# Counting steps from each range's first tile, first message chunk in halves, a shorter lead in the last additions

**Profiler page.** How to read it: one execution, slowest core, us unless ns; L and a number is a source line. 1 busy time by engine, 2 the same in 40 slices (tenths; PEclk the granted TensorE clock), 3 DMA queues, 4 the chain that set the end, 5 groups by cost and what they waited for, 6 DMA issues and landing times. The chain is left out here.

```text
span 1540.9 us, 26918 instructions
## 1 busy us (share of the span) xinstructions
PE 1433.7 (93%) x6104; PEld 795.5 (52%) x6115; DVE 933.2 (61%) x2457; ACT 508.4 (33%) x1039; POOL 431.7 (28%) x332
## 2 busy tenths in 40 slices
PE   7999899999999899999999469999999999999980
PEld 6989785444444466666566234444444444444430
DVE  7988724001110365566667567877777767667788
ACT  3011120000000355556556412324333534544411
POOL 0000003200000133332322356455365445533300
PEclk7999999999999999999999789999999999999995
DMA  4000234032121434433444245445445444543501
GB/s 143 0 0 0 78 130 152 35 122 73 71 88 38 155 107 123 126 127 116 123 140 133 71 138 161 146 141 159 133 136 147 139 117 144 152 129 111 173 1 67
DMA packets 96799, 167.28 MB, mean 109 GB/s; under 512 B 36399, under 2 KB 36650, under 8 KB 96686
## 3 DMA queue, kind: packets, MB, share of 16 engines
q1 hardware_dynamic: 50989, 90.27, 17.3%
q0 software_dynamic: 45696, 75.84, 17.2%
HBM read 139.83 MB, written 26.07 MB: 108 GB/s over the span
## 5 line engine op out<-in xcount | busy, mean ns | idle before, releaser
L1376 PE MATMUL ps<-PR,S 125*128 125x512 f32 x1352 | 598.1, 603 | 34.9 <-issue 30.9
L1376 PEld LDWEIGHTS ps<-PR,S 125*128 125x128 f32 x1352 | 249.5, 191 | 344.4 <-issue 344.4
L1080 POOL DMA_INDIRECT X<-x_mid,IDX x160 | 293.3, 1833 | 60.8 <-issue 42.7
L1118 DVE TENSOR_TENSOR PR<-X,X 125x256 f32 x640 | 218.2, 422 | 86.1 <-PE ps L1377 76.3
L1118 DVE TENSOR_TENSOR PR<-X,shared_kept 125x256 f32 x640 | 219.6, 422 | 78.6 <-PE ps L1377 76.9
L662 DVE TENSOR_TENSOR RL<-H,RH 128x512 fp32r<-128x512 f32 x240 | 156.9, 685 | 101.6 <-ACT RH L398 84.1
L922 PE MATMUL ps<-W,shared_kept 128*128 x384 | 177.8, 596 | 1.1 <-ACT shared_kept L417 1.1
L655 DVE TENSOR_TENSOR AG<-ps,BB 128x512 f32<-128x512 f32 x40 | 27.6, 691 | 235.4 <-PE ps L872 235.1
L872 PE MATMUL ps<-W,shared_kept 128*128 128x512 f32 x320 | 142.5, 599 | 0.4 <-DVE AG L655 0.4
L872 PE MATMUL ps<-W,XT 128*128 128x512 f32 x320 | 140.6, 593 | 0.0
L791 PE MATMUL ps<-W 125*128 125x128 bf16 x1960 | 122.6, 221 | 0.0
(11 more groups left out here) (196 smaller groups left out, 1292.8 us busy)
## 6 DMA issues: line engine op xcount, KB each, us to landing
shared_kept<-in_edge_attr SPq DMA_DIRECT2D x10, 2000.0 KB
X<-in_edge_attr SPq DMA_DIRECT2D x9, 2000.0 KB
hidden<-H SPq DMA_DIRECT2D x40, 256.0 KB, 2.0
W<-in_Wl SPq DMA_DIRECT2D x8, 1024.0 KB, 5.8
W<-in_Wr SPq DMA_DIRECT2D x8, 1024.0 KB, 8.5
BB<-in_bl SPq DMA_DIRECT2D x28, 256.0 KB, 4.3
counts<-X SPq DMA_DIRECT2D x10, 640.0 KB, 3.0
X<-x_mid,IDX POOLq DMA_INDIRECT x160, 7.3
```

The lines of the kernel that those rows point to most:

```text
L1080: nc.gpsimd.indirect_dma_start(out=X1[half][0:EP, j, :], out_offset=None, in_=dram["x_mid"], in_offset=bass.IndirectOffsetOnAxis(ap=IDX[0: ...
L1118: ins = nc.vector.tensor_tensor(PR[c % 2][0:EP, :, j * EXT:(j + 1) * EXT], X1[half][0:EP, :, bass.ds(off[j], EXT)], X2[half][0:EP, :, bass ...
L1376: nc.tensor.matmul(bank, onehot, PR[c % 2][0:EP, j, :], start=False, stop=True, skip_group_check=True)
```

**Old kernel.**

| | before |
|---|---|
| median of 3 runs | 1545.31 us (1541.1 to 1549.48) |
| the profiled execution: time, span | 1542.67 us, 1540.9 us |
| TensorE matmul busy | 1433.7 us (93% of the span) |
| VectorE busy | 933.2 us (61%) |
| ScalarE busy | 508.4 us (33%) |
| GpSimd busy | 431.7 us (28%) |
| mean granted TensorE clock | 0.966 |

**Reference program.**

```python
# inputs: dst = sort((1250 * uniform**2).astype(int32)), src random
def _L0_gnn_ref(x, gate_W, gate_b, Wl, bl, Wr, edge_index):    # 4 experts, top 2, 2 layers each
    gates = softmax(x @ gate_W + gate_b); top_v, top_i = top_k(gates, 2)
    def sage_conv(h, W_l, b_l, W_r):
        aggr = segment_sum(h[src], dst) * inv_deg
        return aggr @ W_l + b_l + h @ W_r
    ...    # relu after each layer; sum of the chosen experts' outputs times top_v
def _L1_gnn_ref(x_nodes, x_edges, path_coeffs, src, dst, path_indices):    # 64 paths, 16 segments of 32
    x1, x2 = x_nodes[src].reshape(-1, 16, 32), x_edges.reshape(-1, 16, 32)
    contrib = path_coeffs[None, :, None] * x1[:, i1, :] * x2[:, i2, :]
    edge_out = zeros.at[:, i3, :].add(contrib)
    return zeros.at[dst].add(edge_out)
x = layernorm(x + L0(x)); x = layernorm(x + L1(x, edge_attr))
```

**Patch.** The counting steps of a range begin at its first tile, not at a multiple of 4; 4 padding columns behind the last tile match nothing. First tile and number of steps are worked out from the flags of the 160 tiles, not of 40 blocks. The copy of the flags is made after the counting, the windows of the message groups and their flags after the first layer's tiles 3 and 7. In the message stage group 0's gathers take their indices from `src` directly, the upper 4 tiles first; its first products are made for the upper and then the lower 4 tiles, ahead of the loop, and TensorE begins at the upper half. At the end the first half of the nodes is 8 paths ahead of the second, not 16.

```diff
-        first_and_end(bp3, NB, NT, blocks[:, 0, :], blocks[:, 1, :])
-        first_and_end(gp3.rearrange("p w g -> p g w"), NT, NG, keep["windows"][:, :, 0], keep["windows"][:, :, 1])
+        first_and_end(cnt, ET, NT, firsts, ends, asc, q, m1, m2, wide)
+        step(nc.vector.tensor_tensor(ends, ends, firsts, ALU.subtract))
+        step(nc.vector.tensor_scalar(s4, asc[:, 0:NB].unsqueeze(1).broadcast_to([1, NT, NB]), float(BLK), None, ALU.mult))
+        step(nc.vector.tensor_tensor(s4, ends.unsqueeze(2).broadcast_to([1, NT, NB]), s4, ALU.is_gt))
+        step(nc.vector.tensor_reduce(ends, s4, AX.X, ALU.add))
+        nc.vector.tensor_copy(blocks[:, 0, :], firsts)
+        step(nc.vector.tensor_copy(blocks[:, 1, :], ends))
...
-            with dve.Fori(lo, hi) as b:
+            with dve.Fori(0, steps) as b:
                 at = dve.snap(done, min_val=0, max_val=NT * NB)
+                dve.reg_mov(tile, b * BLK)
+                dve.reg_add(tile, tile, lo)
+                first = dve.snap(tile, min_val=0, max_val=ET - 1)
                 for j in range(BLK):
                     dve.wait_ge(oh_free, at * BLK + j + 1)
-                    nc.vector.tensor_scalar(ohs[0:EP, j, :], iota16[0:EP, :], srcF[:, bass.ds(b * BLK + j, 1)], None, ALU.is_equal)
+                    nc.vector.tensor_scalar(ohs[0:EP, j, :], iota16[0:EP, :], srcF[:, bass.ds(first + j, 1)], None, ALU.is_equal)
...
+            if n == 3:
+                groups_windows()
+            if n == 7:
+                flags()
...
-        gather(0, 0)
+        for j in [*range(G // 2, G), *range(G // 2)]:
+            nc.gpsimd.indirect_dma_start(out=X1[0][0:EP, j, :], out_offset=None, in_=dram["x_mid"],
+                                         in_offset=bass.IndirectOffsetOnAxis(ap=keep["src"][0:EP, j:j + 1], axis=0)).then_inc(head_loaded if j >= G // 2 else x1_loaded[0], 16)
...
+        off = load_paths(0)
+        dve.wait_ge(head_loaded, 16 * (G // 2))
+        dve.wait_ge(x2_loaded[0], 16 * G)
+        multiply(0, 0, off, slice(G // 2, G)).then_inc(head_ready, 1)
+        dve.wait_ge(x1_loaded[0], 16 * (G // 2))
+        multiply(0, 0, off, slice(0, G // 2)).then_inc(products_ready, 1)
...
+                if (half, c) == (0, 0) and not isinstance(turn, int):
+                    with dve.If(turn > 0):
+                        off = load_paths(0)
+                        chunk()
+                        dve.sem_inc(waited_v, 1)
...
-            add(0, 0, j)
+            if j % 2:
+                add(0, j // 2)
...
-        for c in range(NC - 1):
-            dve.wait_ge(stored, (NG - 1) * NC + c + 2)
-            for j in range(PC):
-                add(1, c, j)
-                add(0, c + 1, j)
+        for n in range(PATHS - LEAD):
+            add(1, n)
+            if (n + LEAD) % PC == 0:
+                dve.wait_ge(stored, (NG - 1) * NC + (n + LEAD) // PC + 1)
+            add(0, n + LEAD)
...
+                if late and 0 in tiles:
+                    pe.wait_ge(products_ready, (g + 2) * NC + c + 1)
+                    pe.sem_inc(waited_t, 1)
...
+                if half == 0 and c == 0:
+                    pe.wait_ge(head_ready, 1)
+                    with pe.If(turn > 0):
+                        pe.wait_ge(products_ready, (g + 2) * NC + c + 1)
+                        pe.sem_inc(waited_t, 1)
```

More of the change, by code:

```diff
@@ L27 @@
 BLK = 4
-NB = ET // BLK
+NB = (ET + BLK - 1) // BLK
+TAIL = BLK
 G = 8
@@ L119, in experts_stage @@
     dst = wbytes.bitcast(I32)[0:EP, rest:rest + ET]
-    srcF = wbytes[0:EP, rest + ET:rest + 2 * ET]
+    srcF = wbytes[0:EP, rest + ET:rest + 2 * ET + TAIL]
     iota32 = AGX[:, 0, :].bitcast(I32)
@@ L461, in vector_program @@
         dve.wait_ge(idx_loaded, 48)
-        nc.vector.tensor_copy(srcF, keep["src"][:, :])
+        nc.vector.tensor_copy(srcF[:, 0:ET], keep["src"][:, :])
+        nc.vector.memset(srcF[:, ET:], 0.0)
+        nc.vector.memset(keep["dstF"][:, ET:], -1.0)
         nc.vector.tensor_scalar(keep["path"][:, :], keep["path"][:, :], EXT, None, ALU.mult)
-        step(nc.vector.tensor_scalar(keep["dstF"][:, :], dst, -1.0, float(NP), ALU.max, ALU.min))
+        step(nc.vector.tensor_scalar(keep["dstF"][:, 0:ET], dst, -1.0, float(NP), ALU.max, ALU.min))
         for w in range(NT + 1):
-            last = nc.vector.tensor_scalar(ge[:, w, :], keep["dstF"][:, :], float(w * P), None, ALU.is_ge)
+            last = nc.vector.tensor_scalar(ge[:, w, :], keep["dstF"][:, 0:ET], float(w * P), None, ALU.is_ge)
         step(last)
@@ L477, in vector_program, with first_and_end @@
         dve.sem_inc(counts_read, 1)
[L478 to L492, removed]
+        wide = AGX[0:1, :, :].rearrange("p k n -> p (k n)")[:, NP + NT * ET:NP + 2 * NT * ET]
+        asc, q = scratch_row[:, 0:ET], scratch_row[:, ET:2 * ET]
+        m1, m2 = scratch_row[:, 2 * ET:2 * ET + 20], scratch_row[:, 2 * ET + 20:2 * ET + 40]
+        firsts, ends = scratch_row[:, 2 * ET + 40:2 * ET + 40 + NT], scratch_row[:, 2 * ET + 60:2 * ET + 60 + NT]
+        s4 = scratch_row[:, 4 * ET + 60:4 * ET + 60 + NT * NB].rearrange("p (w b) -> p w b", w=NT)
+        step(nc.vector.tensor_copy(asc, iota32[0:1, 0:ET]))
+        def first_and_end(flags, size, n, lo, hi, asc, q, m1, m2, wide):
+            s = wide[:, 0:n * size].rearrange("p (n s) -> p n s", n=n)
+            r = m1[:, 0:n]
+            step(nc.vector.tensor_scalar(q[:, 0:size], asc[:, 0:size], -1.0, 200.0, ALU.mult, ALU.add))
             step(nc.vector.tensor_tensor(s, flags, q[:, 0:size].unsqueeze(1).broadcast_to([1, n, size]), ALU.mult))
             step(nc.vector.tensor_reduce(r, s, AX.X, ALU.max))
-            step(nc.vector.tensor_scalar(r, r, -1.0, 100.0, ALU.mult, ALU.add))
+            step(nc.vector.tensor_scalar(r, r, -1.0, 200.0, ALU.mult, ALU.add))
             step(nc.vector.tensor_scalar(r, r, float(size - 1), None, ALU.min))
@@ L503, in first_and_end, with groups_windows @@
             step(nc.vector.tensor_copy(hi, r))
-        first_and_end(bp3, NB, NT, blocks[:, 0, :], blocks[:, 1, :])
-        first_and_end(gp3.rearrange("p w g -> p g w"), NT, NG, keep["windows"][:, :, 0], keep["windows"][:, :, 1])
-        nc.vector.memset(m2, 0.0).then_inc(ranges_ready, 1)
+        first_and_end(cnt, ET, NT, firsts, ends, asc, q, m1, m2, wide)
[5 more added lines that the diff above has]
+        step(nc.vector.tensor_copy(blocks[:, 1, :], ends))
+        nc.vector.memset(m2, 0.0).then_inc(ranges_ready, 1)
+        def groups_windows():
+            row = INV[0:1, :]
+            gp3 = row[:, 0:NT * NG].rearrange("p (w g) -> p w g", w=NT)
+            step(nc.vector.tensor_reduce(gp3, keep["present"][:, :, :].rearrange("p w (g k) -> p w g k", k=G), AX.X, ALU.max))
+            step(nc.vector.tensor_scalar(row[:, 500:500 + NT], STEPS[0:1, 0:NT], 1.0 / P, None, ALU.mult))
+            first_and_end(gp3.rearrange("p w g -> p g w"), NT, NG, keep["windows"][:, :, 0], keep["windows"][:, :, 1], row[:, 500:500 + NT], row[:, 520:520 + NT], row[:, 540:540 + NG], row[:, 560:560 + NG], row[:, 600:600 + NT * NG])
         for i in range(len(SPANS)):
@@ L597, in lists @@
             step(nc.vector.tensor_scalar(EXPERT[:, 1, 0:SLOTS], experts, -1.0, NE - 1.0, ALU.mult, ALU.add))
-            flags()
             dve.sem_inc(entries_ready, 1)
@@ L615, in vector_program @@
         dve.sem_inc(oh_free, BLK)
-        done = dve.alloc_register("oh_blocks")
+        done, tile = dve.alloc_register("oh_blocks"), dve.alloc_register("oh_tile")
         dve.reg_mov(done, 0)
         with dve.Fori(0, NT) as w:
-            lo = dve.value_load(blocks[0:1, 0, bass.ds(w, 1)], min_val=0, max_val=NB - 1)
-            hi = dve.value_load(blocks[0:1, 1, bass.ds(w, 1)], min_val=1, max_val=NB)
-            with dve.Fori(lo, hi) as b:
+            lo = dve.value_load(blocks[0:1, 0, bass.ds(w, 1)], min_val=0, max_val=ET - 1)
+            steps = dve.value_load(blocks[0:1, 1, bass.ds(w, 1)], min_val=1, max_val=NB)
+            with dve.Fori(0, steps) as b:
                 at = dve.snap(done, min_val=0, max_val=NT * NB)
+                dve.reg_mov(tile, b * BLK)
+                dve.reg_add(tile, tile, lo)
+                first = dve.snap(tile, min_val=0, max_val=ET - 1)
                 for j in range(BLK):
                     dve.wait_ge(oh_free, at * BLK + j + 1)
-                    nc.vector.tensor_scalar(ohs[0:EP, j, :], iota16[0:EP, :], srcF[:, bass.ds(b * BLK + j, 1)], None, ALU.is_equal)
-                    nc.vector.tensor_scalar(ohd[0:EP, j, :], iota16[0:EP, bass.ds(w * P, P)], keep["dstF"][:, bass.ds(b * BLK + j, 1)], None, ALU.is_equal).then_inc(oh_ready, 1)
+                    nc.vector.tensor_scalar(ohs[0:EP, j, :], iota16[0:EP, :], srcF[:, bass.ds(first + j, 1)], None, ALU.is_equal)
+                    nc.vector.tensor_scalar(ohd[0:EP, j, :], iota16[0:EP, bass.ds(w * P, P)], keep["dstF"][:, bass.ds(first + j, 1)], None, ALU.is_equal).then_inc(oh_ready, 1)
                 dve.reg_add(done, done, 1)
```

(96 more changed lines are left out.)

**Effect.** Run time went down by 0.68%.

The kernel takes 1534.80 us (median of 4 runs, 1532.78 to 1535.84) against 1544.86 us before (median of 4, 1541.1 to 1549.48): a ratio of 0.9932, 95% interval 0.9903 to 0.9961. The profiled execution has a span of 1530.7 us, 10.2 us less than before. The stretches of the two traces add up to that. Each stretch begins where the one above it ends.

The account below looks back on a forecast made before the run. The prediction took TensorE to bound the kernel where the change acts, except at the message start and tail. Its terms, 7.5 + 6 + 0.4 - 1.3 = 12.6 us less, gave 1533 us, range 1525 to 1544.

Parts of the forecast that it names:

- Number of counting steps: Counting stage: steps beginning at each range's own first tile number about 46 instead of 49, 12 tiles less, saving 7.5 us.
- The search over all 160 tiles is hidden: Counting start: the longer search for first tiles ends while TensorE still works on the gate logits, costing nothing.
- Message start: Group 0's first chunks: last gather about 1.1 us sooner, second chunk near 900.5 instead of 906.35, 6 us less.
- Flags moved: Counting stage: moving the message groups' flags frees VectorE, but TensorE waited only 0.4 us there; 0.4 us less.
- Tail: End of kernel: a shorter lead moves VectorE's adds and removes none; about 0, against 0.3 us of new waits.
- Branches in the message loop: Message loop: the extra branches may take 1 us more.
- The other side: Counting steps, message loop: unhidden register steps and branches, no gather gain, 7 us lost; about 1554 us; slower given 0.07.

**Why the prediction was right, and where it was right by chance.**

The main cause is the counting stage: it takes 128.06 us instead of 138.03, and 10.0 us of the 10.1 us between the medians are there. With the counting part alone (and the moved flags) put into the kernel before, it took 1533.03 us against 1542.56 us; with the halved first message chunk alone, 1543.60 us against the same 1542.56 us.

The forecast was 1533 us with a sum of 12.6 us saved. The measured 1534.80 us lies near it, but two large terms were wrong in opposite directions: by these two traces 5.5 us too much at the message start met 2.7 us too little in the counting. In this the nearness is luck. Times "after the clearing" count from VectorE's zeroing of SUM, where the message stage starts.

- **Number of counting steps (right).** The destinations' density gave 46 steps instead of 49; the trace has 1840 matmuls, 184 tiles, 46 steps. Three ranges lose a step, and these three are 7.35 us shorter together; forecast 7.5 us.
- **What else the counting saves (missed, 2.7 us).** A range used to need two register loads on TensorE, its first and its last step, and now needs one, their number. Ahead of the four ranges that begin a turn of the outer loop TensorE stood still 0.62 to 0.73 us less, and these ranges were 0.62 to 0.74 us shorter; with one unused load put back, the same four were longer again by 0.55 to 0.72 us. In the odd ranges the shorter pause won nothing, since VectorE's flags (0.625 us a tile) then set the pace instead of TensorE's matmuls (0.614 us). The forecast took only tiles into account. The Trainium skill's page "DMA: Bandwidth & Descriptors", section "Latency and other measured facts", gives about 600 ns as the floor of a tensor_load; if the register load here is one, the 0.62 to 0.64 us measured at one turn agrees.
- **The search over all 160 tiles is hidden (right).** VectorE finished it at 22.6 us, and TensorE worked on the gate logits, which come before the counting, until 31.6 us.
- **Message start: "The second chunk then waits for VectorE only and starts near 900.5: 6 us less" (wrong: 0.5 us).** This step failed at three places. First, the last gather did not land sooner: it went out 14.7 us after the clearing instead of 14.9, not the forecast 1.1 us sooner; the lower half's products began at 20.4 us, where before all products of the first chunk began at 20.5 us. The dropped index copy had been hidden behind the store of the last rows, for which the first gather still waits 3.18 us. VectorE then makes the lower half (3.38 us), pauses 1.97 us at the entry of the loop and makes the second chunk's products (5.4 us, half of 10.81 us for two chunks), so these are ready 31.2 us after the clearing; before it was 31.3 us. TensorE could start its second chunk at 32.1 us instead of 35.6, since its first one was done, and this 3.5 us was all there was to gain. Second, the clock: TensorE now stood still for 3.19 us between the two chunks, the granted clock fell from 1.00 to 0.50, and the second chunk took 10.04 us instead of 7.11. With zeros multiplied ahead of the first chunk and in the pause it took 7.13 us. Third, the edge rows of group 1: where the second chunk did run at full clock, group 1's first products waited 3.8 to 3.9 us for a load that had been issued 28.7 to 28.8 us before, and 1.0 to 1.2 us was all that was left of the lead over the kernel before. The 0.5 us is one pair of traces: up to group 1 the two kernels without the halved chunk took 56.59 and 57.71 us after the clearing, and the three that halve it and change nothing else there 55.64, 55.77 and 56.09, so the gain lies between 0.5 and 2.1 us and is not 6.
- **Flags moved (right, small).** Forecast 0.4 us; the stretch from the counting to the slots is 0.65 us shorter. In the five traces with the flags moved it takes 341.2 us, in the two without 341.8.
- **Tail: "about 0" (right).** From the end of the last group's third chunk to the end it takes 54.51 us instead of 54.62. VectorE's chain of additions was moved and not shortened.
- **Branches in the message loop, 1 us (half of it shown).** Groups 1 to 19 take 0.94 us more than before, but a kernel without these branches takes about as long (559.86 us against 559.92). Chunk by chunk the two differ: at two chunks, about 377 and 501 us after the clearing, TensorE starts 0.51 to 0.56 us after the start of the last multiplication ahead of them in all five traces with the halved chunk's code and 0.27 to 0.30 us in both without. That is 0.5 us that this code costs; the rest is not told from the spread of the traces.
- **The other side, "about 1554 us" (added up wrongly).** Its own terms, 9.2, 10 and 7 us lost against 7.5 and 0.4 us gained, give 18.3 us more, about 1564 us; 1554 leaves out the 10 us of the loop turns. The added register steps did not show: VectorE takes 0.625 us for the flags of a tile before and after.

Two more differences between the two traces are as large among kernels with the same code there. The first counting matmul came at 32.57 us instead of 34.99, with a granted clock of 0.60 instead of 0.52 between 20 and 25 us, among the gate logits; over the five traces with the new counting code it came at 32.6 us twice and between 34.3 and 34.9 us three times. The slots took 2.51 us longer, and over these five traces they lie between 355.7 and 358.4 us. The two about cancel.

**What to carry to other kernels.**

Count what a loop costs per turn beside its body: a register load at the head of a loop turn is time in which a full engine stands still, and the profile shows it as "issue". Then ask which engine sets the pace once it is gone: here VectorE did in half of the ranges. An early start at the head of a stage is worth only what is left at the next thing that everybody waits for: follow the path to the second group's data before counting it. And a start in pieces puts a pause between the pieces, which can cost the clock.

**What the runs showed of the hardware.**

- A register load on TensorE made it stand still 0.62 to 0.64 us longer at one loop turn, 0.55 to 0.73 us over four. In the middle of the loop body, between two ranges of one turn, putting it back made the pause 0.4 to 0.7 us longer but the range only 0.1 to 0.3 us, as TensorE had been waiting for VectorE there.
- A pause of TensorE of 3.19 us was followed by a clock near one half for the first seven matmuls (10.04 us for 16), as was one of 3.05 us in the kernel with the load put back (10.07 us); in the kernel with the halved chunk alone a pause of 3.62 us was not (7.13 us). Whether the clock falls was not the same from run to run.
- The 2 MB load of edge rows took 28.7 us beside the gathers, about 71 GB/s. Issued 5.9 us sooner, 0.2 us ahead of the last gather, it made that gather land 11.3 us after its issue instead of 5.6. The Trainium skill's page "DMA: Bandwidth & Descriptors", section "Issuing engines are not separate DMA queues", says that DMAs issued by SyncE and GpSimd run on the same 16 engines and interleave; this run agrees.
